# Causal attention on two sequences in lockstep: scores and row maxima alternate by blocks of four banks instead of bank by bank

## What was changed

The change moves the `yield` of both engines out of the loop over the four banks. TensorE now issues all four masks of a set and VectorE takes all four maxima of it before turning to the other slot. The counting of the two semaphores follows the new order (`at_by`), and TensorE waits once for all four banks of its slot's last set instead of once for each bank.

```diff
+        def at_by(m, n, s):
+            return 2 * m * ((n - 1) // m) + m * s + (n - 1) % m + 1
...
 # VectorE
                         for r in range(4):
-                            dve.wait_ge(b_sc, at(4 * t + r + 1, s))
+                            dve.wait_ge(b_sc, at_by(4, 4 * t + r + 1, s))
                             V_.tensor_reduce(z.b_mx[:, ib, 4 * r + j:4 * r + j + n],
                                              z.bank(r)[:, 0:n * w].rearrange("p (n w) -> p n w", n=n), AX.X, ALU.max).then_inc(b_max, 1)
-                            yield
-                    dve.wait_ge(b_max, at(4 * len(SCORE_SETS), s))
+                        yield
+                    dve.wait_ge(b_max, at_by(4, 4 * len(SCORE_SETS), s))
...
 # TensorE
                         w = P * (ib + 1)
+                        if t:
+                            pe.wait_ge(b_max, at_by(4, 4 * t, s))
                         for k in range(n):
                             for r in range(4):
-                                if t and k == 0:
-                                    pe.wait_ge(b_max, at(4 * (t - 1) + r + 1, s))
                                 rows_ = head_rows(r)
                                 mm(bank(r)[:, w * k:w * (k + 1)], b_qm[rows_, j + k, P * ib:P * (ib + 1)], b_k[rows_, 0:w],
                                    start=k == 0, stop=False)
                         for r in range(4):
                             diag = ...
                             mm(diag, ident_bf, causal_mask..., start=False, stop=True).then_inc(b_sc, 1)
-                            yield
+                        yield
```

## The computation

```python
scores = jnp.einsum('bhsd,bhtd->bhst', q, k) * scale
causal = jnp.triu(jnp.ones((S, S), dtype=bool), k=1)
neg = jnp.finfo(scores.dtype).min
scores = jnp.where(causal[None, None], neg, scores)
probs = jax.nn.softmax(scores, axis=-1)
ctx = jnp.einsum('bhst,bhtd->bhsd', probs, v)
```

## Where the time went without the edit

| | before |
|---|---|
| median of 3 runs | 4712.1 us (4699.21 to 4713.05) |
| the profiled execution's own time | 4718.67 us |
| its span | 4717.0 us |
| PE busy | 3651.8 us, 77% |
| DVE busy | 2249.8 us, 48% |
| ACT busy | 1674.9 us, 36% |
| POOL busy | 1019.8 us, 22% |
| PE share of the chain that ended last | 48% |
| DVE share of that chain | 16% |
| mean granted TensorE clock | 0.81 |

### One profiled run, no edit

The page is one execution under the profiler, slowest core; times in us unless marked ns, Lnnn a source line. Parts: engine busy times, 40 slices in busy tenths (PEclk is TensorE's granted clock), DMA queues, the critical chain, the costliest instruction groups (busy, mean ns, idle before and its releaser), DMA issues.

```text
span 4717.0 us, 55676 instructions
## 1 busy us (share of the span) xinstructions
PE 3651.8 (77%) x19898; PEld 1882.1 (40%) x19898; DVE 2249.8 (48%) x6019; ACT 1674.9 (36%) x3845; POOL 1019.8 (22%) x1432
## 2 busy tenths in 40 slices
PE   5797678876797778877877778777778688787777
PEld 3444344433444344433333334243334343343433
DVE  4434855176524755185434343434434453445343
ACT  1233320542133321442533425425425344254253
POOL 0111510242011510143113122222121131212211
PEclk9768786888778876887888887878978778878798
DMA  1000000000000000001121211211111212111111
GB/s 77 5 1 1 5 5 1 1 0 10 0 1 1 5 1 1 1 0 35 39 42 39 41 43 31 46 33 39 33 43 34 56 21 51 34 39 39 34 39 35
DMA packets 88867, 113.25 MB, mean 24 GB/s; under 512 B 17121, under 2 KB 82657, under 8 KB 87138
## 3 DMA queue, kind: packets, MB, share of 16 engines
q1 hardware_dynamic: 88546, 109.18, 9.9%
HBM read 33.66 MB, written 4.19 MB: 8 GB/s over the span
## 4 chain that ended last, share of the span: by engine, by line
PE 48%; DVE 16%; SPq 11%; ACT 8%; issue 8%; DMA 5%; POOL 4%; DVEq 0%; POOLq 0%
SPq L376 11%; PE banks L1588 6%; PE banks L1339 4%; DMA work<-work 4%; PE banks L1523 4%; PE banks L1361 4%; PE banks L1544 3%; ACT work L719 3%; PE banks L1502 3%; PE banks L1560 3%; PE banks L1503 2%; PE banks L1303 2%; DVE work L1150 2%; DVE work L1142 2%; PE banks L1374 2%
## 5 line engine op out<-in xcount | busy, mean ns | idle before, releaser
L504 POOL TENSOR_TENSOR work<-work,weights_e 128x224 f32<-128x224 f32 (+15 forms) x512 | 339.6, 665 | 1421.3 <-PE banks L1544 1421.3
L1544 PE MATMUL banks<-work,weights_e 32*64 32x32 f32 (+15 forms) x4096 | 421.1, 494 | 211.2 <-DMA work<-work 185.0
L714 ACT ACTIVATE work<-work 128x448 f32<-128x448 f32 (+15 forms) x512 | 334.5, 656 | 660.5 <-DVE work L1113 660.4
L1113 DVE TENSOR_TENSOR work<-banks,e_hidden_table 128x448 f32<-128x448 f32 (+15 forms) x512 | 367.0, 721 | 164.2 <-PE banks L1544 164.1
L1560 PE MATMUL banks<-work,weights_e 128*64 128x32 f32 (+15 forms) x2048 | 406.5, 484 | 45.6 <-ACT work L714 45.6
L1127 DVE CUSTOM_DVE_ANT_0 work<-banks,work 128x224 f32<-128x224 f32 (+15 forms) x512 | 225.9, 441 | 395.8 <-PE banks L1560 370.8
L1576 PE MATMUL banks<-weights_a,work 128*128 128x128 f32 x1280 | 282.7, 369 | 140.8 <-DVE work L1142 104.3
L1544 PEld LDWEIGHTS banks<-work,weights_e 32*64 32x64 f32 x4096 | 130.6, 156 | 456.2 <-DMA work<-work 230.9
L1588 PE MATMUL banks<-work 128*64 128x128 f32 x2560 | 303.6, 400 | 6.6 <-ACT work L724 6.6
L1155 DVE TENSOR_TENSOR work<-banks,work 128x128 f32<-128x128 f32 x32 | 9.3, 292 | 605.2 <-PE banks L1595 605.2
L1576 PEld LDWEIGHTS banks<-weights_a,work 128*128 128x128 f32 x1280 | 197.9, 179 | 233.6 <-issue 88.5
(11 more groups left out here) (267 smaller groups left out, 6156.2 us busy)
## 6 DMA issues: line engine op xcount, KB each, us to landing
work<-w_proj_dram SPq DMA_DIRECT2D x8, 2560.0 KB, 10.1
work<-work SPq DMA_DIRECT2D x32, 256.0 KB
work<-work SPq DMA_DIRECT2D x32, 240.0 KB
work<-work SPq DMA_DIRECT2D x32, 224.0 KB
work<-work SPq DMA_DIRECT2D x32, 208.0 KB
work<-work SPq DMA_DIRECT2D x32, 192.0 KB
work<-work SPq DMA_DIRECT2D x32, 176.0 KB
work<-work SPq DMA_DIRECT2D x32, 160.0 KB
```

Source lines behind the costliest of these rows:

```text
L504: G.tensor_tensor(f, f, e_bias_table[:, table_at(ib, g):table_at(ib, g) + w], ALU.add).then_inc(e_fk, 1)
L714: A(hid, hid, ACT.Gelu).then_inc(e_gelu, 1)
L1113: V_.tensor_tensor(e_hidden[:, n % 2, :, 0:w], PS[:, k:k + 2, 0:w], e_hidden_table[:, :, first:first + w], ALU.add).then_inc(e_hadd, 1)
L1544: ins = mm(PS[at:at + 64, 2 + 2 * (n % 2) + r // 2, 0:width(ib, g)], W["e_mix_scores"][rows_, 64 * r:64 * (r + 1)], f[rows_, :], start=Tru ...
```

## Timing with the edit

Faster: a run takes 2.6% less time than it did.

The kernel with the change takes 4588.6 us (median of 4 runs, 4580.08 to 4593.13), the one before 4711.9 us (4 runs, 4699.21 to 4713.05). The ratio is 0.9742, with a 95% interval of 0.972 to 0.9764: 123.3 us less. The profiled execution took 4589.62 us by its own time, with a span of 4587.9 us. The changed file has five lines more above the pass, so lines 977, 1339 and 1343 of before are now 982, 1344 and 1348.

What follows compares the result with a forecast made beforehand. Neither engine was taken to bound the score stage alone: TensorE and VectorE wait in turn. Of VectorE's idle, (122.3 - 8) x 0.82 = 93 us go, so 4712.1 - 93 = 4619 us, range 4595 to 4648.

Steps and rivals of the forecast that it cites:

- The main cause: Score pass: TensorE fills one slot's four banks while VectorE reads the other's four; 93 us less.
- The step that failed: 384-wide sets: TensorE at the low clock sets a round of about 4.4 us; 2.25 of 2.75 us idle go.
- the start of each pass: Each pair's score stage: about 2 us of VectorE idle kept for the start, 8 us of the 122.3.
- the 2.2 us of the forecast: 384-wide sets: TensorE's cost for one slot's block, 1.66 us of scores and about 0.53 of masks.
- The alternative that was named for the full clock: Score stages: denser TensorE gets the high clock, VectorE sets the pace, nearly all 114 us go; some 4598 us.
- The way to the other side: Score rounds: slots' blocks do not overlap, 8.2 us instead of 6.65, 68 us more, 4780 us; slower given 0.03.

## Afterwards

### Why the time fell further than predicted

The forecast was 4619 us, with a range of 4595 to 4648. The time is 4588.6 us: the direction was right, but the gain of 123.3 us exceeds the 93 that were forecast, and the time lies below the range.

The main cause is the one that was named: one slot's four banks are filled while the other slot's four are read. VectorE then hardly waits for scores any more: its wait for them over the whole kernel fell from 122.3 to 8.9 us. Both engines have to go in blocks for it. VectorE in blocks with TensorE alternating by bank gave 33 us; TensorE in blocks with VectorE alternating by bank cost 32 us. Both of these kept TensorE's single wait for four banks, so that alone is not the gain. The other explanation, that a faster TensorE makes the gain by itself, does not hold: half the score columns in the old order brought only 60 us, and the new order with all of TensorE's work in the pass doubled still brought 82. So the order itself brings about two thirds of the gain, and TensorE's lower price at the high clock the last 40 us.

The step that failed is that TensorE, "still at the low clock", "then sets a round of about 4.4 us, and 2.25 of the 2.75 us idle go, 82%" (a round is one set of 384-wide scores for both slots). The round measured 3.71 us, and TensorE does not set it. In the new order TensorE was granted 0.93 of full speed over the first of the four score passes, and 1.00 in the 384-wide sets. There a block costs it 0.93 us of scores and 0.40 of masks, and it waits 0.60 us for VectorE before each. All of the steady wait goes, 113.4 us in all instead of 93, and only the start of each pass keeps some. That is 20 of the 30 us by which the gain was put too low. In these sets no run shows a TensorE that sets the pace of the new order at the low clock: in the kernel with doubled TensorE work it did set the pace there, and it was granted 1.00. That kernel also shows what the step was worth: at its price of 2.06 us a block, a little under the 2.2 us of the forecast, the time ends 40 us higher, within 10 us of the forecast.

The Trainium skill, on the page "TensorE: Matmul & The Clock Gate", section "A second HAM failure mode: psum-queue depth-cycling", tells of a kernel whose TensorE, cycling through PSUM banks, pauses so often between groups of matmuls that its clock swings between the two levels. The traces agree only in part. The kernel before, whose matmuls start bank by bank behind waits, was granted 0.61 over the first score pass, but a steady 0.50 from 238 to 259 us, and the changed kernel pauses 0.60 us before every block of the 384-wide sets and was granted 1.00 there.

The alternative that was named for the full clock, 4598 us, was still too high by 9, mostly because it counted the idle time alone and took the maxima's busy time as fixed. With fewer gaps, the 352 instructions take 194.2 us in the records instead of 201.6, as an instruction without a gap ahead begins before the record of the one ahead has ended. The Trainium skill, page "Perfetto Trace Analysis", section "Optimizing Scalar/DVE Operations", says that the write acknowledgement at the end of an instruction overlaps with the next. The trace agrees: one instruction of 384 elements is recorded with 0.56 us, while four of them in a row take 1.86 us. VectorE stood still before 88 of the 352 in the kernel before and before 8 in the changed one, and 80 x (0.56 - 1.86 / 4) = 7.6 us is an estimate of that effect from these rows. The idle time that went (113.4 us) and this overlap (7.4 us) make 120.8 us, against the 123.3 measured.

The way to the other side, that the blocks of the two slots would not overlap because of the coarser wait, did not come: VectorE worked through 46.09 us of the first pass in one piece. The fear was not empty, though: TensorE in blocks without VectorE in blocks did end in turns, with a round of 6.98 us against 6.65 before and 8.2 feared.

What exactly lets the clock rise was not isolated. The runs show only that the same blocks of matmuls ran at the low level when TensorE waited 2.65 us in each round of 6.98, and at the high one when it waited 0.60 us in every 1.86.

### What to carry to other kernels

When two engines work in lockstep on two buffers, look at which buffer the last wait of each turn belongs to: if consumer and producer both alternate in small steps between the buffers, all buffers come free together and the engines take turns. Let both alternate by whole buffers; changing one side alone gave 33 us less or 32 us more here, both together 123 us less. Cost the bound of the new order with TensorE at either level of its clock, since a new order can change the level (here from 0.55 to 1.00 in the 384-wide sets). When the engine that feeds the consumer leaves it no wait, take the back-to-back spacing of the consumer's instructions and not their recorded length.

### What was not expected of the hardware

The recorded busy share of TensorE did not tell its clock. Between 235 and 258 us of the kernel before it was recorded busy for 22.71 of 23.00 us and granted 0.55; between 235 and 250 us of the kernel after it was recorded busy for 10.09 of 15.00 us and granted 1.00. In the old order with half the score columns, it was recorded busy for all of the 23 us from 235 to 258 and granted 0.50. With every matmul of the new order doubled it was recorded busy for all of the same 23 us and granted 1.00. One difference is how the matmuls start: one bank at a time behind waits in the first and the third, four banks together in the second and the fourth. It is not the whole of it: with TensorE in blocks and VectorE alternating by bank, four banks also started together, and between 235 and 258 us TensorE was recorded busy for 13.00 of 23.00 us and granted 0.55.
